# A graph network's last stage: four spreads of a block placed singly among the next block's VectorE operations

## The edit

Before, a block's four spreads are made in one run after the following block's message, and one count tells TensorE and ScalarE that all four are there. After, each of the four stands alone among the following block's one-hots and message operations, and each raises the count; TensorE waits for the count of each chunk before that chunk's six matmuls; ScalarE waits for four counts where it waited for one. The type one-hot moves behind the first one-hot, and the fourth one-hot behind the message's last product.

```diff
-            dve.sem_inc(s["l_sc"], LB)
+            dve.sem_inc(s["l_sc"], 4 * LB)
...
-            def spread(b, par):
-
-                dve.wait_ge(s["l_twin"], b + 1)
-                for k in range(4):
-                    ins = v.tensor_tensor(mst[:, par, k, :, :].rearrange("p m (a z) -> p m a z", z=2),
-                                          bc(hl2[:, par, k, :, :].unsqueeze(2), [P, C2P, SA // 2, 2]),
-                                          bc(amask[:, bass.ds(b * 4 + k, 1), :].rearrange("p o (a z) -> p o a z", z=2), [P, C2P, SA // 2, 2]), ALU.mult)
-                ins.then_inc(s["l_sc"], 1)
+            def spread(b, par, k):
+
+                if k == 0:
+                    dve.wait_ge(s["l_twin"], b + 1)
+                v.tensor_tensor(mst[:, par, k, :, :].rearrange("p m (a z) -> p m a z", z=2),
+                                bc(hl2[:, par, k, :, :].unsqueeze(2), [P, C2P, SA // 2, 2]),
+                                bc(amask[:, bass.ds(b * 4 + k, 1), :].rearrange("p o (a z) -> p o a z", z=2), [P, C2P, SA // 2, 2]), ALU.mult).then_inc(s["l_sc"], 1)
...
+                dve.wait_ge(s["l_mm"], b + 1)
+                one_hot(b, par, 0)
                 if after:
                     types(b + 1, (par + 1) % LB)
-                dve.wait_ge(s["l_mm"], b + 1)
-                one_hot(b, par, 0)
                 dve.wait_ge(s["l_dot"], b + 1)
                 v.tensor_reduce(la[:, par, :], ldot[:, par, :, :], AX, ALU.add).then_inc(s["dve_step"], 1)
                 one_hot(b, par, 1)
+                if before:
+                    spread(b - 1, (par - 1) % LB, 0)
                 dve.wait_ge(s["dve_step"], n0 + 1)
                 v.tensor_tensor(la[:, par, :], la[:, par, :], lcw[:, bass.ds(b * 4, 4)], ALU.mult).then_inc(s["dve_step"], 1)
                 one_hot(b, par, 2)
+                if before:
+                    spread(b - 1, (par - 1) % LB, 1)
                 dve.wait_ge(s["dve_step"], n0 + 2)
                 v.tensor_tensor(lm[:, par, :, :], lg[:, par, :, :], bc(la[:, par, :].unsqueeze(2), [P, 4, C]), ALU.add).then_inc(s["dve_step"], 1)
-                one_hot(b, par, 3).then_inc(s["l_oh"], 1)
+                if before:
+                    spread(b - 1, (par - 1) % LB, 2)
                 dve.wait_ge(s["dve_step"], n0 + 3)
                 v.tensor_tensor(lm[:, par, :, :], lm[:, par, :, :], lh[:, par, :, 0:C], ALU.mult).then_inc(s["l_msg"], 1)
+                one_hot(b, par, 3).then_inc(s["l_oh"], 1)
                 if before:
-                    spread(b - 1, (par - 1) % LB)
+                    spread(b - 1, (par - 1) % LB, 3)
                 dve.wait_ge(s["l_hi"], b + 1)
...
-            spread(NB - 1, LB - 1)
+            for k in range(4):
+                spread(NB - 1, LB - 1, k)
...
                 act.wait_ge(s["l_lo"], b + 1)
-                act.wait_ge(s["l_sc"], b + 1)
+                act.wait_ge(s["l_sc"], b * 4 + 4)
...
             def scatter(b, par, first=False, last=False):
                 pe.wait_ge(s["l_oh"], b + 1)
-                pe.wait_ge(s["l_sc"], b + LB + 1)
                 for k in range(4):
+                    pe.wait_ge(s["l_sc"], b * 4 + (4 * LB + 1 + k))
```

## The program it belongs to

```python
gate = silu(edge_attr @ W1.T + b1) @ W2.T + b2          # per edge, made earlier
ei, ej = emb[atom_z[src]], emb[atom_z[dst]]
adapt_logit = jnp.sum(ei * (ej @ adaptW.T), axis=-1, keepdims=True)
gate = gate + adapt_logit
cw = jnp.where(distances < CUTOFF, 0.5 * (jnp.cos(jnp.pi * distances / CUTOFF) + 1.0), 0.0)
mj = node_mult[dst]
msg = gate * h[dst] * (cw * mj)[:, None]
agg = jax.ops.segment_sum(msg, src, num_segments=N)
tot = jax.ops.segment_sum(mj, src, num_segments=N)
agg = agg / jnp.clip(tot, 1e-08, None)[:, None]
x = h + agg                                            # then a layernorm
```

## The kernel as it stood

| | |
|---|---|
| time, median of 3 (lowest, highest) | 1838.32 us (1830.35, 1841.53) |
| the profiled execution's own time | 1830.24 us |
| its span | 1828.2 us |
| mean granted TensorE clock, share of full speed | 0.911 |
| TensorE matmul, busy | 1510.1 us (83%) |
| VectorE, busy | 1131.5 us (62%) |
| GpSimd, busy | 986.8 us (54%) |
| ScalarE, busy | 409.4 us (22%) |
| share of the chain that ended last: gathers of L559 | 22% |

### Its profile

The page is one execution under the profiler, slowest core; times in us unless marked ns, Lnnn a source line. Parts: engine busy times, 40 slices in busy tenths (PEclk is TensorE's granted clock), DMA queues, the critical chain, the costliest instruction groups (busy, mean ns, idle before and its releaser), DMA issues.

```text
span 1828.2 us, 29912 instructions
## 1 busy us (share of the span) xinstructions
PE 1510.1 (83%) x8813; PEld 995.3 (54%) x8813; DVE 1131.5 (62%) x3383; ACT 409.4 (22%) x748; POOL 986.8 (54%) x1273
## 2 busy tenths in 40 slices
PE   5999999796999789979598899929787777778775
PEld 3555555475666566657566677715444444444443
DVE  5999999726344354442422470549787777887877
ACT  1444444312111110001001091202222222222220
POOL 1322222677777677777710000077777777777770
PEclk9999999897999899978578899959999999999997
DMA  4211211201111321110000000073233332333330
GB/s 106 64 56 57 62 55 60 49 2 21 39 39 40 105 63 29 31 46 11 4 2 1 0 2 21 7 99 88 78 84 80 78 80 78 80 84 81 81 96 15
DMA packets 126576, 94.88 MB, mean 52 GB/s; under 512 B 53942, under 2 KB 112243, under 8 KB 126387
## 3 DMA queue, kind: packets, MB, share of 16 engines
q1 hardware_dynamic: 97250, 69.33, 13.8%
q0 software_dynamic: 27648, 24.55, 6.8%
q10 hardware_dynamic: 1608, 0.06, 0.1%
HBM read 72.77 MB, written 21.09 MB: 51 GB/s over the span
## 4 chain that ended last, share of the span: by engine, by line
PE 46%; POOL 22%; DVE 13%; issue 9%; DMA 4%; ACT 3%; POOLq 2%; DVEq 0%; ACTq 0%; SPq 0%
POOL adj L559 22%; PE ps L1445 21%; PE ps L1490 5%; DVE H L658 5%; PE ps L1341 3%; PE ps L1471 2%; PE ps L1519 2%; PE ps L1603 2%; PE ps L1347 2%; PE ps L1533 2%; PE ps L1370 2%; DMA adj<-hv_nodes,H 1%; ACT adj L1276 1%; PE ps L1622 1%; DVE H L659 1%
## 5 line engine op out<-in xcount | busy, mean ns | idle before, releaser
L1622 PE MATMUL ps<-adj 128*128 128x392 f16 x2496 | 453.7, 341 | 113.8 <-DVE adj L1064 113.6
L559 POOL DMA_INDIRECT adj<-hv_nodes,H x416 | 455.1, 1094 | 132.7 <-issue 125.3
L536 POOL DMA_INDIRECT zst<-in_node_type,zix x416 | 418.2, 1005 | 156.6 <-issue 131.9
L1445 PE MATMUL ps<-adj,H 128*96 128x384 f16 (+1 forms) x2200 | 389.1, 340 | 48.4 <-ACT H L1213 48.4
L1622 PEld LDWEIGHTS ps<-adj 128*128 128x128 f16 x2496 | 243.0, 101 | 296.0 <-DVE adj L1064 114.3
L1445 PEld LDWEIGHTS ps<-adj,H 128*96 128x96 f16 x2200 | 278.8, 128 | 152.9 <-issue 51.4
L658 DVE TENSOR_SCALAR H<-dinv_q,big 128x400 f16<-128x400 f16 x784 | 199.9, 315 | 26.7 <-PE ps L1341 26.5
L1341 PE MATMUL ps<-H 128*128 128x400 f16 x784 | 162.6, 340 | 21.5 <-DVE H L659 20.1
L1058 DVE TENSOR_SCALAR adj<-adj,H 128x784 f16<-128x784 f16 x416 | 177.0, 427 | 0.0
L505 POOL COPY big<-big 128x12 f32 x196 | 31.5, 200 | 224.5 <-DVE H L659 182.6
L545 POOL IOTA adj<- 128x784 f16 x1 | 0.8, 786 | 258.5 <-PE ps L1445 258.5
(11 more groups left out here) (288 smaller groups left out, 1693.8 us busy)
## 6 DMA issues: line engine op xcount, KB each, us to landing
adj<-type_src_rows SPq DMA_DIRECT2D x104, 119.0 KB
adj<-gate_edges SPq DMA_DIRECT2D x104, 96.0 KB
S<-in_edge_attr SPq DMA_DIRECT2D x104, 80.0 KB
zst<-in_node_type,zix POOLq DMA_INDIRECT x416
adj<-hv_nodes,H POOLq DMA_INDIRECT x416
S<-relu SPq DMA_DIRECT2D x24, 216.0 KB
gate_edges<-big SPq DMA_DIRECT2D x26, 192.0 KB, 2.2
gate_edges<-S SPq DMA_DIRECT2D x26, 192.0 KB, 2.0
```

The lines of the kernel that those rows point to most:

```text
L536: g.indirect_dma_start(out=zst[:, j % 2, k:k + 1], out_offset=None, in_=d["node_type"][:, None], in_offset=bass.IndirectOffsetOnAxis(ap=zi ...
L559: g.indirect_dma_start(out=lh[:, b % LB, k, :], out_offset=None, in_=HV_d, in_offset=bass.IndirectOffsetOnAxis(ap=ldst[:, c:c + 1], axis=0 ...
L1445: ins = mm(ps[0:C2P, bank + c, 0:hw], hview[:, t, gi, :, :].rearrange("p h f -> p (h f)"), adj[:, t, QCOL[q] + c * hw:QCOL[q] + (c + 1) * ...
L1622: ins = mm(ps[:, 2 * g_ + c, 0:SH], mst[:, par, k, 2 * FW * g_:2 * FW * (g_ + 1), :].rearrange("p m a -> p (m a)"), ohn[:, par, k, c * SH: ...
```

## A guess before measuring

The prediction took GpSimd's gathers to bound the last stage; 416 gathers, each 0.05 us shorter, save 20 us, and nothing is counted for TensorE's earlier start. From 1838 us that gives 1818 us, between 1796 and 1842 us.

## Measured

The edit cost 0.54% of the run time.

| | before | after |
|---|---|---|
| time, median of 17 runs each (lowest, highest) | 1834.59 us (1823.45, 1843.03) | 1843.85 us (1839.23, 1853.89) |
| span of the profiled execution | 1828.2 us | 1840.8 us |
| mean granted TensorE clock, share of full speed | 0.911 | 0.916 |

The kernel after takes 1.0054 of the time before, with a 95% interval of 1.0037 to 1.0072: slower by half a per cent, where a gain of 20 us was forecast.

A forecast was written before the change was run, and what follows sets the result against it.

The forecast's parts named there:

- What bounds the stage: Last stage: GpSimd sets the pace, a gather costing 1.098 + 0.305 = 1.40 us, a block of four 5.61 us.
- TensorE's earlier start is worth nothing: Last stage: earlier spreads let TensorE start about 2 us sooner, but it isn't the bound, so nothing is counted.
- extra counts cost nothing: TensorE's extra waits cost nothing, since a chunk's six matmuls last longer than the step from one spread to the next.
- A gather is held by VectorE until a row of operations is over: A gather begun 0.33 us into four unbroken spreads (1.15 us) took 1.92 us, as if held until they were over.
- Broken up, a spread should hold a gather about as a one-hot does: Last stage: with spreads standing singly, the mean gather falls from 1.098 us to about 1.05 us.
- The mean gather of 1.05 us, a gain of 20 us: Last stage: 416 gathers x 0.05 us = 20 us, all on the path, from 1838 us to 1818 us.
- The strongest way to the other side: Close float16 operations act as one long hold: blocks about 5.9 us, time 1868 us; slower by over 1% given 0.12.

## Afterwards

### Why the prediction was wrong

**What bounds the stage: right.** The prediction said that GpSimd, which gathers node rows for the messages, sets the pace. It goes from one gather to the next and hardly waits for anybody (5.2 us of waits for VectorE in the stage), and the length of a gather sets the time. The stage of gathers grew by 17.5 us, the 416 gathers by 475.1 - 455.1 = 20.0 us.

**TensorE's earlier start is worth nothing: right.** TensorE's wait for the spreads fell from 107.4 us to 47.7 us, and with one wait for all four spreads put back the time was the same (1.0068 against 1.0054 of the time before). The other half of that step, that extra counts cost nothing, depends on the order: a count per spread alone, in the kernel before, made it 1.0056 (1.0034 to 1.0078); with the spreads placed singly and the type one-hot where it was, the time was 1.0186 with the four counts and 1.0187 without.

**A gather is held by VectorE until a row of operations is over: right, and it is the cause.** The prediction read this from one gather of 1.92 us that met the four spreads. With the spreads of the kernel after made one-input operations in the same places (0.255 us each instead of 0.349 us, the mask left out, so that the sums are not the reference's), gathers over 1.4 us fell from 52 to 5 and the time to 0.9741. That only the length of the spreads did this is ruled out: the same four spreads, with both inputs but kept apart by other operations, gave 0.9754.

**"Broken up, a spread should hold a gather about as a one-hot does": this step failed.** It took float32 operations and one-hots for gaps between float16 spreads. A one-hot is a gap in so far as it holds a gather only to its own end (1.10 us for a gather that met one, 0.94 us undisturbed); float32 sums and products are none: what holds a gather for long is an unbroken row of operations with two inputs in SBUF, of either type. The gather that began 0.14 us ahead of spread, sum, spread and product took 2.11 us and ended 0.82 us after the product; with spreads of 0.55 us instead of 0.35 us, which no longer read float16 pairs, the longest gather grew to 2.42 us. The sum had stood alone between two one-hots; the change put it between two spreads and so made a new row of 1.15 us out of two spreads, the sum and the product. The Trainium skill, on the page "SBUF — State Buffer", section "Who interferes with whom", has the rule that a VectorE instruction with two SBUF inputs contends with a GpSimd instruction that reads SBUF. With it the runs agree: 52 long gathers with two-input spreads, 5 with one-input spreads.

**The mean gather of 1.05 us, a gain of 20 us: wrong sign.** It went from 1.094 to 1.142 us. The estimate weighed how long a row is and not which gather begins in it. The gain was there, 23.6 us in the blocks' first gathers, and the last ones lost 42.0 us. **The main cause of the slowdown is that the new row stands where a block's last gather begins:** 50 of 104 last gathers took over 1.4 us, where it had been 16. It is clearest in the kernel before with nothing changed but the places of the four spreads and of the fourth one-hot. There the rows of a block's last gather start VectorE's next message 1.72 us after its end; 2.35 us later the next last gather begins, and the row begins 0.14 us after that. Being held, it delays the next message by as much, so the coincidence repeats: 83 of 104 last gathers took over 1.4 us, and this placement alone costs 1.87% (1.0141 to 1.0232). Before the change the row of product, four spreads and the last operation was longer, but it lay later; it caught a block's first gather in 40 blocks of 104, for about 0.7 us each, and the last one in 16, most of them for about 1.0 us.

**Why the whole change costs only 0.5%.** The move of the type one-hot, which the prediction did not price, takes part of the loss back: with it 50 last gathers take over 1.4 us, without it 76 (1.0186). The traces show most of the difference: with the move 24 last gathers begin 0.15 to 0.20 us into the row, and 18 of them take at most 1.01 us; without it 23 begin 0.10 to 0.12 us into it, and all take 1.85 or 1.86 us. In the old order the same move costs 1.48%, where it lets gathers begin just ahead of the row (17 of 2.6 us). It is thus a matter of phase, to less than 0.1 us, and of no fixed price.

**The strongest way to the other side** was named as one long hold of the float16 operations, at 1868 us. It was priced at a gather of 1.6 to 1.9 us in every block, 1.6% more time. What the placement alone did was near that (a gather of 1.85 to 2.11 us in most blocks, 1.87% more time), by another mechanism: a held gather ended 0.82 us after the product, although a one-hot and a spread followed at once, so the one-hots do not belong to the row. The nearness is luck.

**That the position decides** was shown by a forecast from it, 0.975 to 0.99 of the time before: the same operations, with two-input ones kept apart, mostly by one-hots, took 0.9754 (0.9700 to 0.9807), 1786.49 us, with one gather of 416 over 1.4 us.

### What to carry to other kernels

Where GpSimd issues indirect gathers back to back and sets the pace, look in the timeline for VectorE operations with two SBUF inputs in an unbroken row, count float32 ones among them, and put operations with one SBUF input between them, which hold a gather only to their own end. Price a new order by which gather begins in which row, not by the share of time that VectorE is busy; where the gather's own landing starts the row, the two fall into step, and a coincidence happens in nearly every block. Parts of such a change are not additive, so time each of them alone.

### What the runs showed of the hardware that was not expected

- A held gather ended 0.81 to 0.83 us after the end of the row, whatever the row: spread, sum, spread and product (2.11 us), the same with longer spreads (2.38 us), product, four spreads and the last operation (2.61 us). Undisturbed it took 0.94 us. A one-hot and a spread that ran in those 0.82 us in the first case did not lengthen it. Over the traces of all eleven kernels, 622 of the 639 gathers over 1.4 us end 0.80 to 0.85 us after the end of a row of two-input operations; the other 17 are in the kernel with the longer spreads and end 0.75 to 0.77 us after it.
- The hold can go over the borders of instructions. Each of the four in the row took 0.35 us, and the gather was held for all of them.
- It does not always. A gather that began 0.18 to 0.20 us into a row of four or more such operations took 0.96 to 1.00 us in every case of the last stage, in six traces; it ended about 0.82 us after the row's first operation. Of 69 that began 0.10 to 0.17 us into one, 68 were held to the row's end.
- The same page and section of the Trainium skill tells of a probe in which `tensor_tensor` did not stall a DMA, and infers as the reason that the making of descriptors needs the write interface. For indirect gathers issued by GpSimd the runs here show otherwise, and the measurement decides: spreads as `tensor_tensor` gave 52 gathers over 1.4 us, as `tensor_scalar` 5.
- The hold goes the other way as well, but it is short: with the placement alone, the 28 type one-hots that began 0.47 to 0.56 us after a gather's start took 0.51 to 0.59 us, and most others 0.34 us.
- In the kernel before, 60 gathers began 0.87 us after the product's start; 42 took 1.64 us and 18 took 1.10 us, as if let through before the fourth spread. With the type one-hot moved, all 41 that began there took 1.64 us. What lets some through at a border is open.
